# Zero fills of the key pads and value strips split by address and issued ahead of the second layer norm's rstd

## The edit

The fill of `n_v` moves ahead of the last pair's `a_wide`, behind the last query projection, and gets a semaphore of its own, for which the first writer of `n_v` now waits. The fill of `kpad` becomes two fills, of half 0 behind the last scores and of half 1 behind the last values, and both stand ahead of the second layer norm's rstd. The number of elements filled is the same.

```diff
--- before.py
+++ after.py
@@ -313,7 +313,7 @@
             "ipa_shifted ipa_exp ipa_probs ipa_T ipa_ready "
             "job_full hi_done job_act job_dve a_score a_max a_exp a_turned a_even a_odd a_inv_ready a_wide_done a_inv_full "
             "pv_pair pair_out y_full logits_full w1_hi w1_lo x_hi x_lo gap_ready gap_exp h_full tanh_done hs_ready w2_done expert_done "
-            "zeroed kc_pads_a kc_pads_b raw_scaled q_full qt_done qs_done r_score r_max_done r_exp_done r_turned copied_even "
+            "zeroed values_zeroed kc_pads_a kc_pads_b raw_scaled q_full qt_done qs_done r_score r_max_done r_exp_done r_turned copied_even "
             "copied_odd r_wide_done r_inv_full r_inv_done "
             "pv_full ctx_done c_y_full x3_var x3_rstd x3n_ready x3T_psum node_full node_done "
             "fw_psum fw_done b_rows_full b_rows_done fb_full f_b_done f_b_lo fo_psum f_r_done k0_full k0_hi k0_lo "
@@ -459,17 +459,22 @@
                     chain(g.tensor_scalar(boT[:], cst[:, C_BO0:C_BO0 + D], tanh_g[:, 0:1], None, ALU.mult))
                     g.tensor_tensor(xs[:, :, :], x_in, boT[:].unsqueeze(1).broadcast_to((128, TT, D)), ALU.add).then_inc(Z["bias_rest"], 1)
 
+                if j == PAIRS - 1:
+
+                    pool.wait_ge(*made(("q", PAIRS - 1)))
+                    g.memset(n_v[:, :, :, :, :], 0.0).then_inc(Z["values_zeroed"], 1)
                 pool.wait_ge(Z["a_inv_ready"], j + 1)
                 if j >= 2:
                     pool.wait_ge(Z["a_inv_full"], j - 1)
                 g.tensor_scalar(a_wide[:, j % 2, :, :].rearrange("p t (s d) -> p t s d", s=2),
                                 a_inv[:, :, 2 * j:2 * j + 2].unsqueeze(3).broadcast_to((128, TT, 2, DH0)), 1.0, 0.0,
                                 ALU.mult, ALU.add).then_inc(Z["a_wide_done"], 1)
+
+            pool.wait_ge(Z["a_score"], UNITS0)
+            g.memset(kpad[:, 0, :, :, :].bitcast(F32), 0.0)
+            pool.wait_ge(Z["pv_pair"], PAIRS)
+            g.memset(kpad[:, 1, :, :, :].bitcast(F32), 0.0).then_inc(Z["zeroed"], 1)
             rstd_of(ln_var[1], ln_rstd[1])
-
-            pool.wait_ge(Z["pv_pair"], PAIRS)
-            g.memset(kpad[:, :, :, :, :].bitcast(F32), 0.0)
-            g.memset(n_v[:, :, :, :, :], 0.0).then_inc(Z["zeroed"], 1)
             pool.wait_ge(Z["zeroed"], 1)
             pool.wait_ge(Z["xk_done"], 2)
             for n in range(H1):
@@ -1567,6 +1572,7 @@
 
             def value_strips(c):
                 dve.wait_ge(Z["nv_full"], c + 1)
+                dve.wait_ge(Z["values_zeroed"], 1)
                 for o in range(2):
                     last = v.tensor_copy(n_v[:, c % 2].rearrange("p k (j e) c -> p k j e c", e=2)[:, :, :, o, 16 * o:16 * o + 16],
                                   ps[:, 5, 0:TT * D].rearrange("p (k j e c) -> p k j e c", k=TT, e=2, c=16)[:, :, :, o, :])
```

## The computation

```python
x = x + tanh(g_xattn[0]) * L0_xattn(layernorm(x), ctx)     # 16 heads of 64, 508 keys, and 4 more keys with a softmax of their own
x = x + tanh(g_ffn[0])   * L0_ffn(layernorm(x))            # 8 experts, 2 per token; this layernorm holds the rstd of the change
x = x + tanh(g_xattn[1]) * L1_xattn(layernorm(x), ctx)     # 8 heads of 16
x = x + tanh(g_ffn[1])   * L1_ffn(layernorm(x))            # 6 nodes of self attention, 8 heads of 16
```

## Where the time went without the edit

| what | before |
|---|---|
| runs, us | 296.49, 299.98, 300.62 (median 299.98) |
| span of the profiled execution, slowest core, us | 297.4 |
| spans of the eight cores, us | 286.2 to 297.4 |
| busy TensorE / VectorE / ScalarE / GpSimd, us | 255.0 / 206.7 / 180.2 / 94.2 |
| TensorE's share of the chain that ended last | 71% |

### One profiled run, no edit

How to read it: one execution, slowest core, us unless ns; L and a number is a source line. 1 busy time by engine, 2 the same in 40 slices (tenths; PEclk the granted TensorE clock), 3 DMA queues, 4 the chain that set the end, 5 groups by cost and what they waited for, 6 DMA issues and landing times.

```text
span 297.4 us, 5894 instructions; the slowest of 8 cores (286.2 to 297.4 us)
## 1 busy us (share of the span) xinstructions
PE 255.0 (86%) x2041; PEld 193.1 (65%) x2041; DVE 206.7 (69%) x490; ACT 180.2 (61%) x507; POOL 94.2 (32%) x149
## 2 busy tenths in 40 slices
PE   2579899999999997299998798749898989898981
PEld 0133465666667565189997586539797979797860
DVE  0265268877855675989575777687878787878854
ACT  2130467666646433146894866577888888888860
POOL 1057750341000014799601000100707070707001
PEclk9999999999979999569999999957999999999996
DMA  7994000000007069400000000000000000000000
GB/s 124 229 257 105 0 0 4 0 2 0 0 2 278 8 207 445 169 1 0 2 0 3 0 2 0 3 0 2 2 0 3 1 2 2 0 3 2 0 2 19
DMA packets 2924, 14.01 MB, mean 47 GB/s; under 512 B 496, under 2 KB 752, under 8 KB 2512
## 3 DMA queue, kind: packets, MB, share of 16 engines
q1 hardware_dynamic: 2896, 13.64, 15.2%
HBM read 13.51 MB, written 0.13 MB: 46 GB/s over the span
## 4 chain that ended last, share of the span: by engine, by line
PE 71%; DVE 12%; ACT 5%; DMA 4%; issue 4%; POOL 2%; SPq 1%; POOLq 0%; DVEq 0%; ACTq 0%
PE ps L873 9%; PE ps L885 9%; PE ps L677 6%; PE ps L910 6%; PE ps L660 6%; PE ps L649 5%; DMA probs<-in_up 4%; PE ps L781 4%; DVE xn L1299 3%; PE ps L762 3%; DVE r_nm L1552 2%; PE ps L588 2%; DVE w L1558 2%; PE ps L951 1%; DVE parts L1565 1%
## 5 line engine op out<-in xcount | busy, mean ns | idle before, releaser
L1198 ACT ACTIVATE pq<-ps,r_nm 128x256 f32<-128x256 f32 (+1 forms) x112 | 56.0, 511 | 4.9 <-DVE r_nm L1552 3.3
L873 PE MATMUL ps<-kpad,parts 128*128 128x256 f32 (+1 forms) x224 | 47.1, 331 | 4.6 <-DVE kpad L1660 2.4
L1552 DVE TENSOR_REDUCE r_nm<-ps 128x2 f32<-128x512 f32 (+1 forms) x64 | 43.5, 684 | 9.5 <-PE ps L873 9.2
L885 PE MATMUL ps<-cst,pq 128*128 128x128 f32 x256 | 39.7, 279 | 6.2 <-DVE w L1558 5.2
L1088 ACT ACTIVATE pq<-ps,nm 128x508 f32<-128x508 f32 x32 | 22.0, 687 | 30.1 <-DVE nm L1381 30.0
L873 PEld LDWEIGHTS ps<-kpad,parts 128*128 128x128 f32 x224 | 32.3, 199 | 7.8 <-issue 7.5
L885 PEld LDWEIGHTS ps<-cst,pq 128*128 128x128 f32 x256 | 29.4, 143 | 11.7 <-issue 6.1
L502 POOL TENSOR_SCALAR kpad<-k_hi 32x256 fp32r<-32x256 f32 x40 | 16.1, 403 | 45.0 <-ACT k_hi L1225 42.2
L1204 ACT COPY w<-ps 128x512 f32<-128x512 f32 x32 | 18.9, 589 | 11.4 <-PE ps L885 10.8
L1558 DVE COPY w<-ps 128x512 f32<-128x512 f32 x32 | 21.9, 685 | 3.5 <-PE ps L885 3.5
L1198 ACT ACTIVATION_READ_ACCUMULATOR pq<-ps,r_nm 128x1 f32 x112 | 23.2, 207 | 0.0
(11 more groups left out here) (229 smaller groups left out, 547.5 us busy)
## 6 DMA issues: line engine op xcount, KB each, us to landing
raw<-in_raw SPq DMA_DIRECT2D x1, 3840.0 KB, 18.8
w<-in_w1T SPq DMA_DIRECT2D x1, 2048.0 KB, 7.8
w<-in_w2T SPq DMA_DIRECT2D x1, 2048.0 KB, 8.9
probs<-in_up SPq DMA_DIRECT2D x2, 512.0 KB, 12.8
cst<-in_cst SPq DMA_DIRECT2D x1, 524.0 KB, 10.5
w_qo<-in_w_qo SPq DMA_DIRECT2D x2, 256.0 KB, 11.1
w_qo<-in_w_qo SPq DMA_DIRECT2D x1, 512.0 KB, 13.9
w_kvc<-in_w_kv SPq DMA_DIRECT2D x2, 192.0 KB, 9.6
```

Of the source, the lines that this page charges most:

```text
L873: last = mm(ps[:, score_bank(i, u), nk * n:nk * n + nk], qs[:, g, 128 * t:128 * t + 128], all_keys(r, part, 4 * g + j), start=(part == 0), ...
L885: last = pe.transpose(ps[:, 2 + u % 2, 128 * n:128 * n + 128], pq[:, at % 4, 128 * n:128 * n + 128], ident)
L1198: last = a.activation(pq[:, place % 4, nk * n:nk * n + nk], ps[:, score_bank(i, u), nk * n:nk * n + nk], ACT.Exp, bias=r_nm[:, t, h:h + 1] ...
L1552: v.tensor_reduce(r_nm[:, t, 4 * g + at[0]:4 * g + at[-1] + 1], ps[:, score_bank(i, u), :].rearrange("p (n k) -> p n k", n=len(at)), AX.X, ...
```

## On the chip

The kernel now needs 3.2% less time.

| | before | with the change |
|---|---|---|
| median of the runs, us | 298.86 (four runs, 296.49 to 300.62) | 288.88 (four runs, 287.57 to 289.54) |
| ratio, 95% interval | | 0.968 (0.960 to 0.976) |
| span of the profiled execution, slowest core, us | 297.4 | 287.7 |
| spans of the eight cores, us | 286.2 to 297.4 | 277.7 to 287.7 |
| busy TensorE / VectorE / ScalarE / GpSimd, us | 255.0 / 206.7 / 180.2 / 94.2 | 252.4 / 198.8 / 180.0 / 95.2 |

The kernel became faster by about 10 us between the medians, and by 3.2% (about 9.5 us) by the ratio. The ratios leave out slow runs, those with the cores of one die behind the others at a lower granted clock and those over 1.5% above the fastest of their kernel; the medians take in all runs.

A forecast was written before the change was run, and what follows sets the result against it. Bound by a serial tail: variance on VectorE, rstd on GpSimd, xn on VectorE, then TensorE's transposes and experts. 7.2 plus 1 for the clock, less about 0.5, is 7.7 us, so 292.3 us, range 288.3 to 297.5 us.

The forecast's parts named there:

- The xn waits for the fills, worth about 7.2 us: Second layer norm: two xn instructions on VectorE take 7.87 us, elsewhere near 0.6 us; about 7.2 us are a hold.
- The fills fit into GpSimd's idle time and end at least half a microsecond ahead of the rstd: GpSimd, idle 7.50 us before the rstd: kpad's halves, 6.92 us, end about 115.2 us; rstd starts about 115.7 us.
- The risk that the fills hold the small softmax instead: Fills hold VectorE's tail work from the small softmax at 109.05 us on; that alone would hand back about 6 us.
- About 0.5 us off for a late rstd and small holds: Around the second layer norm's rstd: about 0.5 us deducted from the expected gain of 7.2 plus 1 us.
- About 1 us for a clock that stays high, and TensorE left nearly without a gap: Experts start about 7.2 us earlier, TensorE nearly without a gap; the clock staying high adds 1 us.

## Review

### Why the prediction was right, and what it had off

The main cause of the outcome is shown: GpSimd's zero fills held VectorE's xn, the last step of the second layer norm, for 7.27 us, and with the change xn is not held. Before, the fills ran from 116.37 to 124.19 us, right behind the rstd; the two xn instructions took 7.87 us and ended with the fills. Now the fills run ahead of the rstd and the same two instructions take 0.60 us, on every core. With the rstd put back ahead of the two kpad fills the kernel took 297.45 us, as long as before (ratio 1.001, 0.996 to 1.006), and xn took 7.02 us; with one half of kpad behind the rstd xn took 3.57 us. With the old order and only the form of xn changed, to one with the rstd as a second tensor, xn took 0.61 us beside the running fill, and the kernel 291.18 us.

- *The xn waits for the fills, worth about 7.2 us.* Right; 7.27 us measured. The Trainium skill, in the page "SBUF — State Buffer", section "Who interferes with whom", says that VectorE and GpSimd share a pair of SBUF ports under an exclusive lock, and that copies, casts and `tensor_scalar` with one SBUF tensor in can contend for it, while an instruction with two SBUF tensors contends only with a GpSimd instruction that reads SBUF. The traces agree: beside a memset, which only writes, `tensor_scalar` (7.87 us) and a cast (2.51 us) were held, while `scalar_tensor_tensor` (0.61 us), a `tensor_tensor` with two SBUF inputs (0.29 us) and a reduce (0.27 us) were not. Nor was a reciprocal (0.35 us) with one SBUF tensor in, so one input alone does not make the hold.
- *The fills fit into GpSimd's idle time and end at least half a microsecond ahead of the rstd.* Right: it had 7.50 us idle, and 0.60 us of it are left.
- *The risk that the fills hold the small softmax instead.* Did not come about: its reduce, reciprocal and multiply took 0.27, 0.35 and 0.29 us inside the fill, as before.
- *About 0.5 us off for a late rstd and small holds.* Half right. The rstd was not late: from rstd to the end of xn 1.36 us were left, nothing beyond the instructions' own time. A small hold is left in the experts: on the slowest core a cast took 0.63 us and ended 0.04 us behind one of GpSimd's copies into `kpad` (119.05 to 120.53 us), while it took 0.17 to 0.18 us on six other cores. In a second profile, taken when the change ran again, the experts took 35.25 us on the two cores with the long cast and 34.61 to 34.65 us on the six with the short one.
- *About 1 us for a clock that stays high, and TensorE left nearly without a gap.* The gain was about right; that TensorE would have nearly no gap was not, as another limit stands behind it. In the 8.00 us of the hold TensorE was busy for 0.49 us; the clock granted in the 7.1 us behind it was 0.50 of full, which is 1.2 GHz, and it was 1.00, 2.4 GHz, in the same stretch after the change (windows of the slowest core; columns: stretch, length, busy time and instructions of TensorE, its weight loads, VectorE, ScalarE and GpSimd, granted clock, DMA share, GB/s). Before:

```profile
116.40:124.40 8.00, 0.49 (x6) 0.30 (x4) 7.94 (x3) 0.32 (x1) 7.79 (x3) 0.64 0.71 303
124.40:131.50 7.10, 6.64 (x21) 5.28 (x22) 5.85 (x20) 3.20 (x9) 5.45 (x4) 0.50 0.00 1
```

With the change:

```profile
115.40:122.50 7.10, 4.92 (x29) 3.94 (x30) 6.21 (x22) 3.87 (x11) 5.48 (x4) 1.00 0.70 295
```

The first eight matmuls of the experts fell from 3.76 to 1.97 us (timelines of TensorE, before and with the change):

```profile
126.41 3.76 PE L759 MATMUL ps<-xnT,w 128*128 128x256 f32 x8
116.73 1.97 PE L764 MATMUL ps<-xnT,w 128*128 128x256 f32 x8
```

Yet the experts as a whole gained only 0.8 us (36.12 to 35.32; 1.5 us, 34.64, in the second profile). The chain shows where the rest went: before, it ran through TensorE's matmuls behind xn; now it goes on in VectorE. Chain of waits before (start us, us, engine, tile, line):

```profile
124.39 0.70 PE ps L525 x2
...
125.54 1.02 PE ps L744 x4
126.56 3.61 PE ps L759 x8
```

With the change:

```profile
114.70 0.60 DVE xn L1304 x2
115.30 1.32 DVE c_k L1457 x2
116.62 0.67 DVE parts L1462 x2
117.29 0.34 DVE x_parts L1469
117.62 0.10 DVE lg L1471
...
118.93 0.69 DVE pq L1481
...
122.29 0.98 PE ps L767 x6
```

TensorE was busy for 4.92 of the 7.10 us behind xn, and idle for 0.97 and 0.74 us ahead of two groups of its matmuls there, waiting for VectorE.
- *The time.* The forecast, 292.3 us, was a gain of 7.7 us; the medians differ by 9.98 us (288.88 us), and by 8.66 us when the change ran again beside 13 runs of the kernel before; by the ratios it is about 9.5 and 7.1 us, so the forecast lies between what the two sets of runs gave. The stages account for 8.1 to 8.8 us, the 7.27 us of the hold and 0.8 to 1.5 us in the experts, and the two ratios, 0.968 and 0.976, have intervals (2.4 to 4.0% and 1.4 to 3.4% less time) that both contain it. The stages behind the experts took 0.4 us more by their medians in the first profile and 1.0 us more in the second, which is not shown to be the change's. Nor is what lies beyond 8.8 us: the stretch from the first rstd to the second takes 92 to 95 us on some cores and 98 to 101 us on others in every kernel that was profiled, also before. The gap opens between the first rstd and the first `a_wide` (25.4 to 27.8 us or 31.1 to 32.8 us), ahead of all that was changed. What puts a core into one group or the other was not tried and stays open.

### What to carry to other kernels

An instruction whose mean is a multiple of its twin's (0.6 us in two layer norms, 7.87 us in the third) and which ends where another engine's long instruction ends may be held rather than slow. Look for that engine's work beside it, and move the work into a stretch where that engine waits anyway and VectorE runs only instructions that are not held. If the work can't move, another form of the held instruction can do nearly the same: one that read its scalar as a second tensor took 0.61 us beside the same fill, though the hold then fell on the next cast. Read what a clock gain is worth from the engine that the chain runs through afterwards: 1.8 us on the first matmuls gave 0.8 to 1.5 us in the stage here.

### What the runs showed of the hardware that was not expected

- Two fills back to back hold VectorE through both: with two fills of 3.51 us behind the rstd, the second of which started 0.06 us before the first had ended, the waiting xn did not get in between them but took 7.02 us.
- A small instruction is held as well: with xn in its other form and the fills as before, a cast of 16 elements a partition took 2.51 us and ended 0.03 us behind the fills; it took 0.34 us in the kernel before.
